# Weight loads moved into the attention's block, second barriers left out, and second PSUM banks, in a twelve-sublayer kernel

### Which function is being tuned?

```
x = x + _L0_xattn_ref(_layernorm(x), ctx_1024, ...)           # 16 heads of 128, rms-normed queries and keys
x = x + _L0_attn_ref(_layernorm(x), ...)                      # rotary, causal, 4 groups of 4 heads
x = x + _L0_ffn_ref(_layernorm(x), ...)                       # 32 experts, top 6, and a shared one
x = x + _L1_xattn_ref(_layernorm(x), ctx_1024, mask, ...)     # masked
x = x + _L1_attn_ref(...);  x = x + _L1_ffn_ref(...)
x = x + _L2_xattn_ref(_layernorm(x), ctx_1024, ...)           # heads of 16, last 16 rows apart
x = x + _L2_attn_ref(...);  x = x + _L2_ffn_ref(...)
x = x + _L3_xattn_ref(_layernorm(x), ctx_1024, mask, ...)     # masked
x = x + _L3_attn_ref(_layernorm(x), ...)                      # 16 heads, biases, causal
x = x + _L3_ffn_ref(...)
```

```
scores = jnp.einsum('bhtd,bhsd->bhts', q, k) / scale
scores = jnp.where(mask, scores, -jnp.inf)
attn = jax.nn.softmax(scores, axis=-1)
out = jnp.einsum('bhts,bhsd->bhtd', attn, v)
```

### What was edited?

1. *Stages and fetches.* The second barrier (line 45, line 61) is gone. SyncE still clears the semaphores behind the block's own barrier. The freed semaphores are not handed out again until the next block has closed (`release_later`, `release_cleared`). The same holds for the attentions' group semaphores and the experts' two.
2. *`wide_attention`.* Before the layernorm only group 0 and the small tables are issued. Group 1, w_o, groups 2 and 3 and the experts' weights are issued from SyncE's program in the attention's block. w_o has a semaphore of its own, for which TensorE waits before the first join.
3. *`context_columns`.* In the masked kind the value sums alternate between banks 3 and 7 and the spread maxima between banks 5 and 6, and the waits are one group looser. The other two kinds keep one bank each.

```diff
+HELD, BLOCKS = [], [0]
+
+def release_later(ctx):
+    HELD.append((BLOCKS[0], ctx.pop_all()))
+
+def release_cleared():
+    BLOCKS[0] += 1
+    while HELD and HELD[0][0] < BLOCKS[0]:
+        HELD.pop(0)[1].close()
...
         with nc.Block() as block:
             yield block, sems
+        release_cleared()
         for s in sems.values():
             nc.sync.sem_clear(s)
-        nc.all_engine_barrier()
+        release_later(ctx)
...
         yield fetched
         nc.sync.sem_clear(arrived)
-        nc.all_engine_barrier()
+        release_later(ctx)
...
-    V_BANK, T_BANK, M_BANK, X_BANK = 3, 4, 5, 6
+    V_BANKS, M_BANKS = ((3, 7), (5, 6)) if kind == "mask" else ((3,), (5,))
+    T_BANK, X_BANK = 4, 6
...
-                        if t == 0 and g >= 1:
-                            pe.wait_ge(S["value_kept"], g)
+                        if t == 0 and g >= len(V_BANKS):
+                            pe.wait_ge(S["value_kept"], g + 1 - len(V_BANKS))
...
-                            last = nc.tensor.matmul(M.bank[V_BANK], rows[0:m, s % 2, t, :], probs[0:m, j % RING, :],
+                            last = nc.tensor.matmul(M.bank[V_BANKS[g % len(V_BANKS)]], rows[0:m, s % 2, t, :], probs[0:m, j % RING, :],
...
-                        if g >= 1:
-                            pe.wait_ge(S["shifted"], NT * g)
+                        if g >= len(M_BANKS):
+                            pe.wait_ge(S["shifted"], NT * (g + 1 - len(M_BANKS)))
...
-        arrived = [ctx.enter_context(nc.semaphore(unique(f"group_in{g}"))) for g in range(GROUPS)]
-        ready = [0] * GROUPS
+        semaphores = ctx.enter_context(ExitStack())
+        arrived = [semaphores.enter_context(nc.semaphore(unique(f"group_in{g}"))) for g in range(GROUPS)]
+        ready = [0] + [16 * 3 * KD] * (GROUPS - 1)
...
-        for g in range(GROUPS):
+        def load_group(g):
             for k in range(KD):
                 for dst, src, n in ((wq, wq_src, 4), (wk, wk_src, KV), (wv, wv_src, KV)):
                     load(g, ...)
+        load_group(0)
+        if rotary:
+            load(0, rot[:, :], A["c_rot128"])
+            load(0, cs[:, :, :], A["c_cs128"])
+        if rows:
+            load(0, qk_bias[:, 0, :], rows["Q"])
...
+        load(0, table[:, 1, :], A[replace])
+        if not rotary:
+            load(0, table[:, 0, :], A["c_keep"])
-                load(g, wo[:, :, :], wo_src)
-        if then:
-            then()
         layernorm(nc, M)
...
+            @block.sync
+            def _(sp):
+                load_group(1)
+                sp.dma_start(wo[:, :, :], wo_src).then_inc(S["wo_in"], 16)
+                for g in range(2, GROUPS):
+                    load_group(g)
+                if then:
+                    then()
+                sp.wait_ge(S["wo_in"], 16)
...
                 def join(u):
                     g, t = divmod(u, 4)
                     pe.wait_ge(S["o_copied"], u + 1)
+                    if u == 0:
+                        pe.wait_ge(S["wo_in"], 16)
...
         for sem in arrived:
             nc.sync.sem_clear(sem)
-        nc.all_engine_barrier()
+        release_later(semaphores)
...
         W.clear()
-        nc.all_engine_barrier()
```

More of the change, by code:

```diff
@@ L407, in _ @@
                                 d = P * (g % U) + 32 * b
-                                last = nc.tensor.matmul(M.bank[V_BANK][32 * b:32 * b + 32, 0:P], vals[0:m, s % 3, t, d:d + 32],
+                                last = nc.tensor.matmul(M.bank[V_BANKS[g % len(V_BANKS)]][32 * b:32 * b + 32, 0:P], vals[0:m, s % 3, t, d:d + 32],
                                                         probs[0:m, j % RING, b * P:(b + 1) * P], start=t == 0,
@@ L432, in _ @@
                         pe.wait_ge(S["most_ready"], g + 1)
-                        if g >= 1:
-                            pe.wait_ge(S["shifted"], NT * g)
+                        if g >= len(M_BANKS):
+                            pe.wait_ge(S["shifted"], NT * (g + 1 - len(M_BANKS)))
                         for b in range(4):
-                            last = nc.tensor.matmul(M.bank[M_BANK][:, b * P:(b + 1) * P],
+                            last = nc.tensor.matmul(M.bank[M_BANKS[g % len(M_BANKS)]][:, b * P:(b + 1) * P],
                                                     most[:, g % 2, b:b + 1].broadcast_to([P, P]), M.ident[:, :],
@@ L504, in _ @@
                                 act.wait_ge(S["divided"], g - 1)
-                            nc.scalar.copy(part[:, g % 2, :], M.bank[V_BANK][:, 0:P]).then_inc(S["value_kept"], 1)
+                            nc.scalar.copy(part[:, g % 2, :], M.bank[V_BANKS[g % len(V_BANKS)]][:, 0:P]).then_inc(S["value_kept"], 1)
                         else:
                             nc.scalar.copy(M.QT[:, g // U, HG * (g % U):HG * (g % U + 1), :],
-                                           M.bank[V_BANK].rearrange("p (h q) -> p h q", h=HG)).then_inc(S["value_kept"], 1)
+                                           M.bank[V_BANKS[g % len(V_BANKS)]].rearrange("p (h q) -> p h q", h=HG)).then_inc(S["value_kept"], 1)
                     if 0 <= i - EXP < NI:
@@ L1111, in wide_attention @@
                          src[n * g:n * g + n, k * P:(k + 1) * P, :].rearrange("h p e -> p h e"))
[L1112 to L1123, removed]
-                load(g, wo[:, :, :], wo_src)
-        if then:
-            then()
+        load_group(0)
[4 more added lines that the diff above has]
+            load(0, qk_bias[:, 0, :], rows["Q"])
+            load(0, qk_bias[:, 1, :], rows["K"])
+            load(0, v_bias[:, :], rows["V"].broadcast_to([P, HEADS * HD]))
+            load(0, o_bias[:, :], rows["O"].broadcast_to([P, DIM]))
+        load(0, table[:, 1, :], A[replace])
+        if not rotary:
+            load(0, table[:, 0, :], A["c_keep"])
         layernorm(nc, M)
@@ L1146, in wide_attention @@
         with stage(nc, "projected", "act_took", "dve_took", "rotated", "s_ready", "s_read", "max_ready", "exp_ready", "p_ready",
-                   "turned", "pT_ready", "o_ready", "o_copied", "out_ready", "added", "step") as (block, S):
+                   "turned", "pT_ready", "o_ready", "o_copied", "out_ready", "added", "wo_in", "step") as (block, S):
+            @block.sync
[7 more added lines that the diff above has]
+                sp.wait_ge(S["wo_in"], 16)
             took = (S["act_took"], S["dve_took"])
@@ L1818, with __init__ @@
     E, F = 32, 96
-    def __init__(self, nc, A, ctx):
+    def __init__(self, nc, A, ctx, semaphores):
         E, F = self.E, self.F
@@ L1827, in __init__ @@
         self.down, self.lower = sb("wd", [P, E * F // P + 2, DIM]), sb("lower", [P, E, E])
-        self.routed = ctx.enter_context(nc.semaphore(unique("route_in")))
-        self.arrived = ctx.enter_context(nc.semaphore(unique("experts_in")))
+        self.routed = semaphores.enter_context(nc.semaphore(unique("route_in")))
+        self.arrived = semaphores.enter_context(nc.semaphore(unique("experts_in")))
         self.count = {self.routed: 0, self.arrived: 0}
@@ L2000, in ffn_L0 @@
         W.clear()
-        nc.all_engine_barrier()
 def attention_and_experts_L0(nc, M, A):
-    with ExitStack() as ctx:
-        W = ExpertWeights(nc, A, ctx)
+    with ExitStack() as ctx, ExitStack() as semaphores:
+        W = ExpertWeights(nc, A, ctx, semaphores)
         attention_L0(nc, M, A, W.issue)
         ffn_L0(nc, M, A, W)
+        release_later(semaphores)
 ROUND = 1.5 * 2.0 ** 23
```

5 lines of the change are left out of this document (3 added, 2 removed).

### What does the profiler show before the change?

The page is one execution under the profiler, slowest core; times in us unless marked ns, Lnnn a source line. Parts: engine busy times, 40 slices in busy tenths (PEclk is TensorE's granted clock), DMA queues, the critical chain, the costliest instruction groups (busy, mean ns, idle before and its releaser), DMA issues. The chain is left out here.

```text
span 3848.4 us, 36893 instructions
## 1 busy us (share of the span) xinstructions
PE 3043.1 (79%) x10814; PEld 1539.6 (40%) x10814; DVE 2425.6 (63%) x3834; ACT 1675.8 (44%) x3333; POOL 1085.5 (28%) x940
## 2 busy tenths in 40 slices
PE   6799999998498979999802368888835689998696
PEld 2344444444265634444501223333324334444363
DVE  7588888885065527777295547777753357775145
ACT  3355555553142226666201146666611146664241
POOL 0013333335000005666200006565610035665000
PEclk9899999999698989999855579999966899999898
DMA  1200000000600020110001010000000111100301
GB/s 39 87 1 18 18 18 18 18 10 1 172 1 1 1 90 27 35 35 10 11 6 51 18 34 9 18 10 1 1 30 11 39 71 35 35 27 1 101 1 39
DMA packets 73351, 110.38 MB, mean 29 GB/s; under 512 B 15776, under 2 KB 61760, under 8 KB 71744
## 3 DMA queue, kind: packets, MB, share of 16 engines
q1 hardware_dynamic: 73152, 108.03, 8.7%
HBM read 106.96 MB, written 1.05 MB: 28 GB/s over the span
## 5 line engine op out<-in xcount | busy, mean ns | idle before, releaser
L695 POOL TENSOR_TENSOR acc<-acc,probs 128x512 f32<-128x512 f32 (+2 forms) x768 | 981.3, 1278 | 803.0 <-ACT probs L514 779.5
L395 PE MATMUL psum<-QT,ctxT 128*128 128x512 f32 (+1 forms) x1248 | 638.9, 598 | 30.8 <-DMA ctxT<-in_ctx_T 28.2
L412 PE MATMUL psum<-probs,ctx_rows 128*128 128x512 f32 (+1 forms) x1248 | 638.9, 598 | 17.1 <-ACT QT L507 6.4
L595 DVE TENSOR_TENSOR probs<-probs,psum 128x512 f32<-128x512 f32 (+2 forms) x832 | 558.6, 676 | 40.8 <-PE psum L436 40.8
L533 ACT COPY probs<-psum 128x512 f32<-128x512 f32 (+2 forms) x624 | 363.8, 583 | 299.5 <-PE psum L395 296.0
L349 PE MATMUL psum<-wk_sb,ctxT 128*128 128x512 f32 (+1 forms) x832 | 391.8, 599 | 29.0 <-DMA ctxT<-in_ctx_T 17.3
L618 DVE SCALAR_TENSOR_TENSOR top<-psum,hidden,top 128x512 f32<-128x512 f32 (+1 forms) x384 | 287.6, 749 | 157.2 <-ACT probs L533 154.9
L692 POOL COPY acc<-probs 128x512 f32<-128x512 f32 x64 | 45.4, 709 | 1165.2 <-ACT probs L514 1165.2
L412 PEld LDWEIGHTS psum<-probs,ctx_rows 128*128 128x128 f32 (+1 forms) x1248 | 233.0, 191 | 325.7 <-issue 274.2
L468 ACT ACTIVATE ksq<-psum 128x1024 f32<-128x1024 f32 (+1 forms) x208 | 212.5, 1022 | 304.5 <-PE psum L349 301.3
L514 ACT ACTIVATE probs<-probs,hidden 128x512 f32<-128x512 f32 (+1 forms) x416 | 299.3, 724 | 59.0 <-DVE probs L595 58.8
(11 more groups left out here) (410 smaller groups left out, 4006.9 us busy)
## 6 DMA issues: line engine op xcount, KB each, us to landing
ctx_rows<-in_ctx_rows SPq DMA_DIRECT2D x24, 832.0 KB, 4.4
ctxT<-in_ctx_T SPq DMA_DIRECT2D x24, 800.5 KB, 5.2
ctxT<-in_ctx_T SPq DMA_DIRECT2D x8, 792.5 KB, 4.3
wq_sb<-in_L_xattn_Wq SPq DMA_DIRECT2D x3, 2048.0 KB, 7.8
wo_sb<-in_L_xattn_Wo SPq DMA_DIRECT2D x3, 2048.0 KB, 9.7
wd<-in_L_ffn_wd SPq DMA_DIRECT2D x1, 3072.0 KB, 11.9
w_q<-in_L_attn_w_aq SPq DMA_DIRECT2D x8, 256.0 KB, 3.5
w_o<-in_L_attn_w_ao SPq DMA_DIRECT2D x1, 2048.0 KB, 10.5
```

Source lines behind the costliest of these rows:

```text
L395: nc.tensor.matmul(M.bank[i % BANKS][0:m, :], key, M.QT[:, s, HG * (g % U):HG * (g % U + 1), :], start=True, stop=True).then_inc(S["scored ...
L412: last = nc.tensor.matmul(M.bank[V_BANK], rows[0:m, s % 2, t, :], probs[0:m, j % RING, :], start=t == 0, stop=t == NT - 1)
L595: nc.vector.tensor_tensor(x, x, M.bank[M_BANK][0:m, :], ALU.subtract).then_inc(S["shifted"], 1)
L695: nc.gpsimd.tensor_tensor(a, a, x, ALU.add).then_inc(S["summed"], 1)
```

### What were the times without the change?

| what | value |
|---|---|
| median of 3 runs | 3847.69 us (3847.55 to 3851.03) |
| the profiled execution's own time | 3850.31 us |
| its span, first to last instruction | 3848.4 us |
| TensorE busy | 3043.1 us (79%) |
| VectorE busy | 2425.6 us (63%) |
| ScalarE busy | 1675.8 us (44%) |
| GpSimd busy | 1085.5 us (28%) |
| mean granted TensorE clock | 0.894 of full |

### What did the forecast say?

No engine bounds the whole span; it is a row of stages, each with its own limit. 49.0 + 19.3 + 48.2 + 12.6 = 129.1 us off the profiled 3850.3 gave 3721.2, so a median of 3718.6 us; range 3703 to 3747.

### Did it help?

Change in run time: -3.5%.

The median fell from 3847.62 to 3714.41 us (3710.53 to 3717.05): a ratio of 0.9652, 95% interval 0.9635 to 0.9668, 133.2 us less where 129.1 were forecast. The profiled execution took 3715.96 us, its span 3714.2.

What follows compares the result with a forecast made beforehand.

Steps and rivals of the forecast that it cites:

- The four terms: Savings predicted for L0's attention start 49.0, L3's attention start 19.3, removed second barriers 48.2 and second banks 12.6 us.
- L0's hole: Before L0's attention TensorE idles while SyncE issues experts' weights; starting at 995.9 instead of 1044.95 saves 49.0 us.
- L3's hole: Before L3's attention TensorE waits on SyncE's issues; starting once c_keep lands, 3602.55 instead of 3621.85, saves 19.3 us.
- Group 1, w_o, groups 2 and 3, the stream: In both attentions, transfers issued inside the block stay hidden and cost nothing; rival that streams hold up engines: 3787, 5%.
- Second barriers: At 103 stage, fetch, attention and expert ends, removing waits and clears from the path saves 48.2 us; bounds 20 to 56.0.
- the ends that wait for a transfer: Some fifteen ends where the next work waits for a transfer issued behind SyncE's clears; only the barrier's part comes back.
- Stalls that the barriers covered: Rival: at some ten ends, such as 938 us, stalls of 0.7 us stay, costing 7 us: 3726, chance 7%.
- Second banks: In two masked cross attentions, spread saves 0.33 and value sum 0.09 us at 15 borders each: 12.6 us; bounds 0 to 13.
- The lower clock in the attentions: Rival: TensorE granted 1.2 instead of 2.4 GHz under the stream in both attentions, 3970 us, chance 2%.
- The signs: Right: first matmuls within 2.5 (L0) and 8 us (L3) of the copy, no L45 or L61 rows, masked stages 6 us shorter.
- those against it: First scores waiting for group 1, TensorE gaps at DMA share near 1, SyncE's clears ending a block, longer wait before L457.

Runs made afterwards that it cites:

- the three parts alone: Kernel before with only second barriers removed, 3794.77 us; only the loads moved into the attention's block, 3777.32 us; only second banks added, 3831.21 us.
- the seven kernels with this gate: Kernels in which TensorE's first matmul of the attention waits as in the changed kernel; L0's attention blocks took 136.50 to 137.34 us.

### Why was the prediction right, step by step?

- **The forecast.** 3718.6 against 3714.41; the mechanism and the additive sum hold, shown by the three parts alone. The four terms miss by -0.7, +1.5, +2.2 and +1.8 us, so the sum is not close because errors cancel.
- **L0's hole, 49.0.** 48.3. Start on the table's landing within 2.5 us of the copy: right (1.7). What I did not count: in the profiled execution the first matmuls stay longer at the lower clock level than before, 1.1 us; over the seven kernels with this gate it is 0.1 to 1.1.
- **L3's hole, 19.3.** 20.8. c_keep landed 6.1 us after its issue instead of the 6.7 taken, and was issued 0.28 us ahead of the copy's end instead of 0.43 behind it: 1.3 of the 1.5 us. The start came 5.9 us behind the copy, within the 8 I gave.
- **Group 1, w_o, groups 2 and 3, the stream: nothing.** Right. First scores 21.5 us after the first matmul in L0 (20.4 before, the difference is the 1.1 above) and waiting for VectorE; in L3 22.6 us after it and without a wait. The streams cost TensorE no idle time in either attention (7.56 and 7.47 us, 5.65 and 5.78), and the run without the experts' stream shows the same.
- **Second barriers, 48.2.** 51 alone, 50.4 in the table. The size was right, its split was not: I put SyncE's wait at 0.19 and the clears at 0.054 each at every end. At the many ends with one or two clears a barrier carries all of it, 0.33 us. To the ends that wait for a transfer I left the barrier's part; the ones that show gave nothing or less (the projections of L1's and L3's cross attentions 1.0 and 0.1 us longer, L1's feed-forward weights 1.5). Among the rest, L2's cross attention gained 4.6 us after the whole change and 5.3 with the barriers alone, spread over its whole loop, of which no edit touches an instruction. The three kernels with the second barriers behind the clears took 581.6 to 581.8 us there, the nine others 575.7 to 578.6, so it goes with the barriers; how is not explained. No term of mine held these 4.6 us. Without them the part is 45.8, so some of its closeness is luck.
- **Stalls that the barriers covered.** The stage behind the long clears at 938 us gave back 2.3 us, in the run of the barriers alone 3.1; in the other three with 38 clears it was 2.4 to 3.2. The start tells more than the length: TensorE's idleness there fell from 4.01 to 1.05 us, while SyncE's 38 clears still take 2.7. At the other three it fell to 1.04 to 1.20. So the stall was SyncE's and left the path, as the prediction had argued; the ends with fewer clears are not told apart. No run shows there a stall of the kind that the Trainium skill (Runtime: NRT & Kernel Launch, section Instruction fetch mechanics) describes.
- **Second banks, 12.6.** 14.2 alone. The mis-sized term is the spread's: 0.33 us for a border, measured 0.39, since the first matmul behind a wait made its pass 0.08 us longer, 1.13 instead of 1.05. The values' 0.09 was right (2.6 over 30 borders). The wait before L474 did not grow (1.33 us from the start of the pair ahead of it to its own, 1.36 before).
- **The lower clock in the attentions.** The granted clock is 0.97 and 0.98, as before.
- **The signs.** Those that were to show it right are there; the masked stages are 7.2 us shorter instead of 6. Of those against it one shows, and costs nothing: at 2745.6 us one block closes on SyncE behind its clears, 3 ns after VectorE.

### What carries over to other kernels?

An end with a block barrier of its own needs no second barrier if the semaphores just cleared are not handed out again before the next block has closed: that was 51 us here, 0.3 us an end and more where many clears stand. Transfers that are not needed at once belong behind the gate of the first matmul, issued from inside the block; then look at what the gate still holds, because in L3 one small table landing last kept TensorE idle for 3.4 us longer than the weights did. Price a removed wait by the next instructions as well: in the masked cross attentions the first one behind a wait ran 0.08 us longer. At a stage's start TensorE's lower clock level can make an earlier start worth nothing (the products with w_gate), and how long it lasts differs between kernels by up to 1 us (L0's attention), so look at several before reading a gain of some tenths.

### What did the runs show of the hardware?

- A DMA's issue on SyncE takes 0.34 to 0.5 us with little outstanding; behind the large wo the mask's took 2.66, and in L3's stream one took 5.23. The queue's order costs SyncE's time, too.
- A barrier of all engines right behind another one took 0.27 us (by the profiles) to 0.31 us (by the medians) of the kernel's time, 0.33 where nothing else was waited for.
- How long TensorE stays at its lower clock level at a stage's start is not set by the start alone: with the same gate it left the level during the fifth to the seventh matmul of L0's attention; at the products with w_gate, started 0.45 us behind the release, during the fifth to the eighth, and started 0.12 us behind it, during the ninth or tenth.
